# Feed-forward rounds of a fused macaron block: the up-projection placed behind the down-projection in TensorE's queue

### Which function is being tuned?

```python
x = x + 0.5 * L0_ffn(layernorm(x))     # 8 experts of hidden width 256, top 2, and 2 shared experts of 256; gelu
x = x + L0_attn(layernorm(x))          # RWKV-like mixing
x = x + 0.5 * L0_ffn(layernorm(x))
x = x + 0.5 * L1_ffn(layernorm(x))     # 16 experts of hidden width 64, top 4 in 2 of 4 groups, shared width 256; silu
x = x + L1_attn(layernorm(x))          # 8 heads, low-rank keys and values
x = x + 0.5 * L1_ffn(layernorm(x))

# a feed-forward stage, dense over the experts:
h = act(einsum('nd,edh->enh', xf, w1) + b1)
y = einsum('enh,ehd->end', h, w2) + b2
moe_out = einsum('ne,end->nd', comb, y)     # comb: the gates of the routed experts, zero elsewhere
```

### What was edited?

In TensorE's queue, in the rounds 4 to N-1 of each chunk, the wait for an activated unit and the up-projection behind it move from the head of the round to behind the down-projection and the gate broadcast. The wait for a gated unit, which stood behind the up-projection, now stands at the head of the round. Nothing else changes: the last four down-projections of a chunk, with the next chunk's first units, and the queues of the other engines stay as they were.

```diff
                 f = S.ffn
                 for u in range(AHEAD, f.N):
-                    pe.wait_ge(S.actd, n * f.N + u - 2)
-                    up(S, n, u)
                     if f.opens_gate(u) and f.last_before(u) >= f.NS:
 
                         pe.wait_ge(S.gated, n * (f.N - f.NS) + f.last_before(u) - f.NS + 1)
                     down(S, n, u - LAG)
                     gate(S, n, u)
+                    pe.wait_ge(S.actd, n * f.N + u - 2)
+                    up(S, n, u)
                     beside_unit(S, u, STEPS_PE, nxt, far)
                     if beside:
                         beside(u)
```

### What did one profiled run look like?

One profiled execution on the slowest core, in us unless ns is written; L12 is line 12 of the kernel. 1 busy time (PEld: TensorE's weight loads), 2 busy tenths in 40 slices (PEclk: granted clock), 3 DMA queues, 4 the chain that ended last, 5 costly groups with the idle time before them and its releaser, 6 DMA issues.

```text
span 894.1 us, 11766 instructions
## 1 busy us (share of the span) xinstructions
PE 787.3 (88%) x3691; PEld 469.4 (52%) x3691; DVE 565.7 (63%) x1448; ACT 551.2 (62%) x950; POOL 366.7 (41%) x333
## 2 busy tenths in 40 slices
PE   3899998635999999889879599999999999998887
PEld 2677775424777776656553344434434433335565
DVE  5646458899645646665789667636765783416653
ACT  3888886403888878777454345654553546765775
POOL 4788897312878867666720000000000000005656
PEclk9899999965999999999985599989999999999999
DMA  8100020000000000000050420032015003000000
GB/s 226 32 0 0 1 118 1 0 0 0 1 1 0 1 1 0 1 0 1 1 133 9 89 54 1 3 83 60 1 28 116 1 1 120 1 1 1 12 12 24
DMA packets 18426, 25.37 MB, mean 28 GB/s; under 512 B 5660, under 2 KB 14280, under 8 KB 18120
## 3 DMA queue, kind: packets, MB, share of 16 engines
q1 hardware_dynamic: 17208, 24.60, 10.7%
q10 hardware_dynamic: 1136, 0.14, 0.1%
q0 software_dynamic: 32, 0.00, 0.0%
HBM read 8.35 MB, written 3.67 MB: 13 GB/s over the span
## 4 chain that ended last, share of the span: by engine, by line
PE 61%; DVE 21%; ACT 7%; issue 5%; POOL 2%; DMA 1%; SPq 1%; ACTq 0%; DVEq 0%; POOLq 0%
PE ps L1012 8%; PE ps L1024 7%; PE ps L1033 7%; PE ps L996 6%; PE ps L707 5%; PE ps L708 5%; PE ps L709 5%; DVE work L1793 4%; PE ps L799 4%; PE ps L796 4%; PE ps L797 4%; DVE hb L1616 3%; PE ps L788 2%; ACT qst L1178 1%; DVE xn L1456 1%
## 5 line engine op out<-in xcount | busy, mean ns | idle before, releaser
L641 POOL TENSOR_TENSOR qst<-hb,qst 128x512 fp32r<-128x512 f32 x144 | 187.3, 1306 | 96.6 <-ACT qst L1178 94.0
L1335 ACT ACTIVATE hb<-ps 128x512 f32<-128x512 f32 x256 | 139.0, 603 | 109.3 <-PE ps L1012 106.7
L1178 ACT ACTIVATE qst<-hb 128x512 fp32r<-128x512 f32 x240 | 150.6, 628 | 60.4 <-DVE hb L1616 59.4
L1616 DVE TENSOR_TENSOR hb<-hb,ps 128x512 f32<-128x512 f32 x192 | 130.1, 685 | 86.8 <-ACT hb L1169 47.7
L630 POOL TENSOR_TENSOR rstd<-mv,neghalf 128x4 f32<-128x4 f32 x24 | 24.5, 1021 | 320.6 <-DVE mv L1441 320.3
L1799 DVE TENSOR_REDUCE mc<-ps 128x1 f32<-128x512 f32 x192 | 122.3, 685 | 51.8 <-PE ps L996 50.9
L641 POOL TENSOR_TENSOR kst<-hb,qst 128x512 fp32r<-128x512 f32 x96 | 124.5, 1306 | 60.8 <-ACT qst L1178 60.1
L1169 ACT ACTIVATE hb<-ps,b1T 128x512 f32<-128x512 f32 x160 | 109.7, 686 | 24.9 <-PE ps L709 24.4
L1012 PE MATMUL ps<-qst,kst 98*128 98x512 f32 x256 | 107.3, 445 | 8.3 <-DMA qst<-mt 3.7
L797 PE MATMUL ps<-qst,kst 128*128 128x512 f32 x240 | 94.6, 394 | 0.0
L1012 PEld LDWEIGHTS ps<-qst,kst 98*128 98x128 f32 x256 | 48.2, 194 | 81.2 <-ACT hb L1335 62.2
(11 more groups left out here) (285 smaller groups left out, 1311.9 us busy)
## 6 DMA issues: line engine op xcount, KB each, us to landing
qst<-qk SPq DMA_DIRECT2D x48, 128.0 KB, 2.5
kst<-qk SPq DMA_DIRECT2D x48, 128.0 KB, 2.5
ffn_split<-qst SPq DMA_DIRECT2D x1, 1920.0 KB, 6.0
qst<-ffn_split SPq DMA_DIRECT2D x1, 1920.0 KB, 7.3
x<-in_L_attn_x_dram SPq DMA_DIRECT2D x2, 512.0 KB, 6.3
hb<-in_L_ffn_w_dram SPq DMA_DIRECT2D x1, 1024.0 KB, 9.3
out_dram<-x SPq DMA_DIRECT2D x4, 256.0 KB, 2.3
ffn_split<-kst SPq DMA_DIRECT2D x1, 640.0 KB, 9.0
```

Of the source, the lines that this page charges most:

```text
L641: nc.gpsimd.tensor_tensor(hidden_lo[u % SLOTS], hslot(S, u, True), hidden_hi[u % SLOTS].bitcast(F32), ALU.subtract).then_inc(hid_lo, 1)
L1178: A(hidden_hi[u % SLOTS], hslot(S, u, True), ACT.Copy).then_inc(hid_hi, 1)
L1335: A(probs[:, n % 2, j, :], ps[:, at % SC_BANKS, :], ACT.Exp, scale=HD ** -0.5).then_inc(A1.ex, 1)
L1616: V.tensor_tensor(hslot(S, u, True), hslot(S, u, False), ps[:, G_BANKS[f.gate(u) % 2], :], ALU.mult).then_inc(S.gated, 1)
```

### How fast was the old version?

| | before |
|---|---|
| time, median of 3 runs | 898.52 us (896.25 to 899.14) |
| profiled execution | 895.9 us, span 894.1 us |
| mean granted TensorE clock | 0.937 of full speed |
| TensorE matmul busy | 787.3 us (88%) |
| VectorE busy | 565.7 us (63%) |
| ScalarE busy | 551.2 us (62%) |
| GpSimd busy | 366.7 us (41%) |
| chain that ended last | TensorE 61%, VectorE 21%, ScalarE 7%, issue 5%, GpSimd 2% |

### What was expected?

The prediction took TensorE's queue to bound the feed-forward chunks. Added waits of 10 and 1 us (10-unit), 5.5 us (20-unit) and 1 us (stage ends) summed to 17, shaved to 16 for hidden delays: 914.5 us, range 904 to 926.

### Faster or slower?

Change in run time: +1.3%.

| | before | after |
|---|---|---|
| time, median | 897.38 us (895.89 to 899.14, 4 runs) | 909.54 us (907.7 to 910.78, 4 runs) |
| profiled span | 894.1 us | 907.5 us |
| mean granted TensorE clock | 0.937 | 0.928 |

The ratio after to before is 1.0133, 95% interval 1.0105 to 1.0162: slower by about 12 us, as forecast in direction, 5 us less than the forecast median. No engine has more work.

The account below looks back on a forecast made before the run.

Parts of the forecast that it names:

- The direction: Whole kernel: slower by over 0.3%, chance 0.88; within 0.3% 0.07; faster by over 0.3% 0.05.
- 0.7 us for each of eight 20-unit chunks (5.5 us): 20-unit stages: three rounds instead of four from up- to down-projection, GpSimd nearly full; 0.7 us a chunk, 5.5 us.
- a stretch that looked full on average: Feed-forward, 230 to 370 us: TensorE busy 136.95 of 140 us, ScalarE and GpSimd 114 each.
- 1.6 us for each 10-unit chunk, 10 us: 10-unit chunks: about one us of gate waits, 0.65 at chunk end, small waits; 1.6 us each, six make 10.
- 1 us for two more: The other two 10-unit chunks, beside the six priced at 1.6 us: 1 us.
- the forecast 0.65: End of a 10-unit chunk: next chunk's first up-projection waits for activation 9, directly behind up-projection 9; about 0.65 us.
- the very route by which the forecast said it could fail: VectorE and GpSimd set the pace, added waits replace existing ones; about 896 us; within 0.3% had chance 0.07.
- 0.69 us for a gate wait that stops three matmuls earlier: 10-unit rounds delayed by VectorE's routing work: TensorE stops three matmuls earlier, about 0.69 us more each, partly overlapping.
- 1 us for the stage ends: Three stage ends without a following chunk lose 0.7 us each, less what overlaps: 1 us.

### Why was the prediction right in direction and size, and which of its terms were wrong?

**Main cause.** The up-projection moved back by one place and the down-projection forward by one, so a down-projection now follows its up-projection after three rounds of the queue instead of four. ScalarE, VectorE and GpSimd have to deliver the hidden parts in between, and they use nearly all of that distance. In the 20-unit stages this is 7.8 of the 13.4 us between the traces, in the 10-unit stages 5.4. With the new order in the 10-unit stages alone the kernel took 898.99 us instead of 909.54, and the 20-unit chunks took what they had before. By the chunks nearly six tenths of the loss come from the 20-unit stages; by the whole times it is three quarters, but in that run 2.4 us came back in the attention stage, which has no part in the change. That it is the order of the work and not the place of a wait was shown from both sides: with only the wait for the gated unit moved to the head of the round the kernel took 896.15 us against 895.98, and with the new order and that wait moved back to the gate broadcast it still took 906.67 us against the same 895.98. GpSimd is one part of it: with its subtraction over 256 of 512 columns in the 20-unit stages, their loss fell from 7.8 to 3.8 us, or from 5.4 to 2.9 without the one chunk whose clock differs. The distance of three rounds itself was never varied by other means.

TensorE's timeline in the third chunk of the first 20-unit stage after the change (start, duration, engine, line, idle before; L799 is the third matmul of a down-projection, the only one that reads GpSimd's low part):

```profile
116.14 0.49 PE L799 MATMUL ps<-qst,kst 128*128 128x512 f32 x1 [0.26 <-POOL qst L641]
...
118.64 0.51 PE L799 MATMUL ps<-kst 128*128 128x512 f32 x1 [0.62 <-POOL kst L641]
...
122.39 0.51 PE L799 MATMUL ps<-qst,kst 128*128 128x512 f32 x1 [0.45 <-POOL qst L641]
```

and VectorE and GpSimd at that time:

```profile
114.79 1.30 POOL L641 TENSOR_TENSOR qst<-hb,qst 128x512 fp32r<-128x512 f32 x1 [1.46 <-ACT qst L1178]
115.92 1.51 DVE L1390 TENSOR_TENSOR qst<-seq,qst 128x1280 fp32r<-128x1280 f32 x1
116.04 3.80 POOL L641 TENSOR_TENSOR kst<-hb,qst 128x512 fp32r<-128x512 f32 x2
```

The subtraction that ended at 116.09 us is the one that the matmul at 116.14 waited for. The next two took 3.80 us together, where one alone mostly takes 1.29: VectorE's splitting of weights for the next stage (L1390) stands beside them. The kernel before has the same two:

```profile
114.83 3.81 POOL L641 TENSOR_TENSOR kst<-hb,qst 128x512 fp32r<-128x512 f32 x2
```

and TensorE does not wait for them there, as its third matmuls come a round later behind their up-projections; the whole chunk has one such wait, of 0.32 us. The shown idle time understates it, because a matmul's modelled end lies 0.16 us behind the next one's possible start: by the distances from start to start, the third matmuls of this chunk lost 2.09 us, against 0.49 before. That is 1.6 of the 1.8 us by which this chunk grew.

**The direction, and 0.7 us for each of eight 20-unit chunks (5.5 us).** Right in kind, 7.8 us in size, and unevenly spread: chunks 2 lost 0.2 us each, chunks 3 lost 1.8 and 1.1, chunks 4 lost 2.5 and 2.0. Chunk 3 of the first stage and the chunks 4 carry work for other stages on ScalarE and VectorE (splitting the next weights, normalising for the next stage), chunk 3 of the second stage has two table loads of 1.28 us on ScalarE, and it is there that three rounds don't suffice. Some 1.3 us of the fourth chunk's 2.5 in the first stage go with a clock that stayed lower for longer: with the gate wait moved back to the gate broadcast, or the last round of each 10-unit chunk put back to the old order, it did not, and that chunk took 39.62 us instead of 40.93. The forecast had priced all chunks alike from a stretch that looked full on average.

**1.6 us for each 10-unit chunk, 10 us, and 1 us for two more.** The step that failed: the sum took each new wait as added time. The chunks lost 0.64 us (the first), 1.1 (the third of the first stage) and up to 1.5 with the clock counted, 5.4 us in all, about half of the 11. The new waits were there, 1.82 us and 0.79 us, the second close to the forecast 0.65. But at the end of such a chunk TensorE had already waited 1.48 us for the next chunk's normalised input, which VectorE delivers after its routing work and the gate products, and this wait fell to 0.23. TensorE came later to a thing that was not ready anyway. What sets the length of this chunk is the chain through ScalarE and VectorE, and it moved by 0.64 us as a whole. The up-projection of unit 4 now stands behind a down-projection, so its activation comes later in ScalarE's queue, and the router's table load behind it as well. The activation before and after the change, and the table load before (the one after is at 370.16 us):

```profile
360.69 0.60 ACT L1169 ACTIVATE hb<-ps 128x512 f32<-128x512 f32 x1 [0.31 <-PE ps L709]
362.11 1.28 ACT L1157 ACT_TABLE_LOAD   x1 [0.17 <-PE ps L750]
```

```profile
369.02 0.60 ACT L1169 ACTIVATE hb<-ps 128x512 f32<-128x512 f32 x1 [1.25 <-PE ps L709]
```

Counted from the chunk's first finishing transpose (359.29 us before, 366.70 after), the load started at 3.46 us instead of 2.82, VectorE's normalised input at 16.81 instead of 16.17, and the chunk ended at 22.83 instead of 22.19. The runs that took single waits away showed the exchange. With the last round of each 10-unit chunk put back to the old order, the 0.8 us wait for the activation fell to 0.2, the one for the normalised input grew from 0.2 to 0.8 us, and the chunk stayed at 22.84 us. With the gate wait moved back to the gate broadcast and so cut to 1.1 us, the one for the normalised input grew to 1.1, at 22.84 again. And with the gate wait alone moved in the old order, where it became 1.2 us, the chunk took 22.20 us instead of 22.19, with the normalised input at 16.18 us. This was the very route by which the forecast said it could fail, one wait replacing another; it held in part in the 10-unit stages, not in the 20-unit ones.

**0.69 us for a gate wait that stops three matmuls earlier.** Too small for the single wait: in the first 10-unit chunk 0.49 became 1.82. Of the 1.33 us, 0.69 are the three matmuls that no longer stand ahead of the wait. The other 0.64 are the chain itself, the same 0.64 as above: the released matmul starts 7.81 us into the chunk after the change and 7.17 before. The forecast moved the waiter and left what it waits for in place. Ahead of what it waits for stand two table loads on ScalarE, for the router's sigmoid and back:

```profile
370.16 1.28 ACT L1157 ACT_TABLE_LOAD   x1
...
371.68 1.28 ACT L1169 ACT_TABLE_LOAD   x1
```

The Trainium skill, "ScalarE: Activation LUTs", section "What ACT_TABLE_LOAD costs", gives about 1283 ns for the load and about 1380 ns for a drain with it. The trace agrees on the load; from the end of the first load to the start of the second are 0.24 us, in which the sigmoid ran, so no such drain is seen between them.

**1 us for the stage ends.** The last chunk of the last stage lost 1.06 us. The last chunk of the first 10-unit stage became 1.0 us shorter in the trace, where waits for normalised input that had been 1.8 us came to 0.6. With the last round of each 10-unit chunk put back to the old order it took 19.88 us, as before the change, so the gain hangs on that round; by what path is not tested.

**The total.** The forecast change was 16 us and the measured one 12. The two large terms missed in opposite ways, 11 us for 5.4 and 5.5 for 7.8, so part of the agreement is luck.

**What stays open.** GpSimd is not the whole of the 20-unit loss. By the distances from start to start, in the chunks 3 and 4 of the second stage the first matmuls of the down-projections, which need ScalarE's high part, lost 1.0 and 1.6 us more than before, and the third matmuls 0.3 and 0.4. How those 1.0 and 1.6 us divide between ScalarE and VectorE was not separated. Nor was the distance itself varied by a longer lag, which the five hidden slots don't allow.

### What carries over to other kernels?

In a software pipeline over several engines, count the rounds between producing and consuming after a reorder, and compare them with the chain's latency in the fullest chunk, not in the average one: swapping two items of a queue moves one of them by a round against the other. Before adding up new waits, look for what bounds the period. If a chain through other engines does, the cost is how much later that chain delivers (0.64 us here), and the new waits ahead of its end only replace the wait for it (1.48 us became 0.23). And when a consumer moves ahead of the producer's feed, both ends of the wait move.

### What did the runs show of the hardware that was not expected?

**The clock fell after single waits of under 2 us.** In the second chunk of the first 10-unit stage the granted clock went to 0.5, the lower of the two levels, right behind the 1.82 us wait of TensorE. The matmuls behind it start 0.43 us apart, and 0.23 at full clock a few microseconds later:

```profile
397.54 0.63 PE L796 MATMUL ps<-qst 128*128 128x512 f32 x1 [1.82 <-DVE hb L1616]
397.97 0.63 PE L797 MATMUL ps<-qst,kst 128*128 128x512 f32 x1
...
402.23 0.40 PE L709 MATMUL ps<-xl,qst 128*128 x1
402.47 0.40 PE L796 MATMUL ps<-qst 128*128 128x512 f32 x1
```

The granted clock of the stretch is the third number from the end:

```profile
397.78:401.19 3.41, 3.41 (x9) 2.31 (x9) 2.26 (x11) 0.74 (x2) 2.91 (x3) 0.50 0.00 0
```

The same happened in the second chunk of the last stage. These chunks took 23.91 and 23.67 us. In the two runs in which the clock didn't fall there (the gate wait moved back to the gate broadcast; the last round of each 10-unit chunk put back), the chunks took 22.91 to 23.02 us. In two others (the new order in the 10-unit stages alone; the new order with half of GpSimd's subtraction) it fell in the first chunk too, which took 23.33 and 23.26 us instead of 22.84. So a drop cost 0.4 to 1.0 us. It was not bound to the wait alone: the same 1.82 us wait in the first chunk of that stage left the clock at full, and so did a 1.8 us wait in the run whose next wait of 0.8 us was taken away. The kernel before has drops of its own elsewhere (149 to 153 us and 442 to 446 us), which move from kernel to kernel and blur whole-kernel differences of 2 to 3 us; the distances between chunk ends don't suffer from those elsewhere. The Trainium skill, "TensorE: Matmul & The Clock Gate", section "Wait — 56ns, not 53.3ns?", gives 426.7 ns from start to start at the lower clock and 215.7 ns at the higher for 512 columns. The trace agrees with the first (0.43 us); at the higher clock it has 0.23 us here, with a weight load beside each matmul.

**GpSimd's work cost far more than its named waits.** TensorE's waits for it came to 2.7 us in the kernel before, yet halving the subtraction in the 20-unit stages made the old order 9 us faster. By the chunks, 6.5 us of it came in the first such stage's fourth chunk (38.48 to 31.97 us), together with a drop of the clock at 149 to 153 us that was gone, and 2.0 us in the second's (34.27 to 32.26 us), where no wait is put down to GpSimd at all and 1.2 us to VectorE. The traces show a path, through VectorE. Some of its instructions that have no operand in PSUM (`ps`) did not get done beside a subtraction of GpSimd, and ended with it:

```profile
329.32 1.29 POOL L641 TENSOR_TENSOR kst<-hb,qst 128x512 fp32r<-128x512 f32 x1 [0.32 <-ACT qst L1178]
329.58 1.10 DVE L1473 TENSOR_TENSOR cmp<-gsum 128x64 bf16<-128x64 f32 x1
```

VectorE's comparison ended at 330.68 us, the subtraction at 330.61. With the subtraction halved, no subtraction was under way at this comparison, and it took 0.22 us:

```profile
322.74 0.22 DVE L1476 TENSOR_TENSOR cmp<-gsum 128x64 bf16<-128x64 f32 x1
```

The product with the gate, which reads one operand from PSUM, took 0.67 to 0.69 us in all its 192 executions. In sum the same 68 VectorE instructions of the fourth chunk took 31.39 us in the first stage and 25.68 with the half subtraction, and 23.56 and 20.32 in the second. It went the other way as well: beside the splitting of weights on VectorE a subtraction took up to 2.55 us, against a median of 1.29. How much of the 9 us this path makes up was not separated from the clock's part.
